# The first query's parts: three transposed and copied instead of four, the fourth slot filled by a second store

## The edit

The transposed tile `q0_t` holds three slots (high, low, middle). TensorE makes six transposes instead of eight, ScalarE copies 768 columns instead of 1024. The sync queue stores those three slots, and then stores the high slot a second time into the fourth slot in DRAM. Each store counts 16 on the same semaphore, so the waits on it go by 32 a batch.

```diff
-        q0_t = sb("q0_t", [P, SLOTS, D], BF16)
+        q0_t = sb("q0_t", [P, PARTS, D], BF16)
...
                 sp.wait_ge(q0_copied, b + 1)
                 plain(sp)
-                sp.dma_start(q0_parts[b], q0_t[:, :, :].rearrange("p t c -> p (t c)")).then_inc(q0_parts_out, 16)
+                sp.dma_start(q0_parts[b, :, 0:PARTS * D], q0_t[:, :, :].rearrange("p t c -> p (t c)")).then_inc(q0_parts_out, 16)
+
+                sp.dma_start(q0_parts[b, :, PARTS * D:SLOTS * D], q0_t[:, Q_HI, :]).then_inc(q0_parts_out, 16)
...
-                free, stored_ = b - 1, b * 16 + 16
+                free, stored_ = b - 1, b * 32 + 32
...
-                for slot, part in enumerate(Q_PARTS):
+                for slot, part in enumerate(Q_PARTS[:PARTS]):
...
                 act.wait_ge(q0_turned, b + 1)
-                act.wait_ge(q0_parts_out, b * 16)
-                act.copy(q0_t[:, :, :].rearrange("p t c -> p (t c)"), ps_t_bf[:, 0:SLOTS * D]).then_inc(q0_copied, 1)
+                act.wait_ge(q0_parts_out, b * 32)
+                act.copy(q0_t[:, :, :].rearrange("p t c -> p (t c)"), ps_t_bf[:, 0:PARTS * D]).then_inc(q0_copied, 1)
```

## The computation

```python
x = x + _L0_xattn_ref(_layernorm(x), ctx_2048, ctx_2048)   # 16 heads of 16, causal
x = x + _L0_ffn_ref(_layernorm(x), ...)                    # linear + top-2 LoRA experts
x = x + _L1_xattn_ref(_layernorm(x), ctx_2048, ctx_2048, gamma)   # 8 heads, 256 queries of 16
x = x + _L1_ffn_ref(_layernorm(x), w1, w2, gamma)          # quantised MLP with gelu
```

```python
scores = jnp.einsum('bhqd,bhkd->bhqk', q, kj) * SCALE
```

## Baseline

| | before |
|---|---|
| median of 3 runs | 427.17 us |
| lowest, highest | 426.69, 431.12 us |
| profiled execution, its own time | 426.11 us |
| its span | 424.2 us |
| PE busy | 320.4 us (76%) |
| DVE busy | 319.1 us (75%) |
| ACT busy | 266.5 us (63%) |
| POOL busy | 231.6 us (55%) |
| chain that ended last, by engine | PE 33%, DVE 23%, DMA 16%, issue 11%, SPq 10% |

### Profiler output for the unedited kernel

How to read it: one execution, slowest core, us unless ns; L and a number is a source line. 1 busy time by engine, 2 the same in 40 slices (tenths; PEclk the granted TensorE clock), 3 DMA queues, 4 the chain that set the end, 5 groups by cost and what they waited for, 6 DMA issues and landing times.

```text
span 424.2 us, 10040 instructions
## 1 busy us (share of the span) xinstructions
PE 320.4 (76%) x3010; PEld 195.6 (46%) x3010; DVE 319.1 (75%) x854; ACT 266.5 (63%) x501; POOL 231.6 (55%) x449
## 2 busy tenths in 40 slices
PE   0135295687799798999989999998767567766784
PEld 0023153454465475655655666565334233444453
DVE  6142343768999789998988989997685456999993
ACT  2123153463577797787777777686365348988993
POOL 6265276675757667676756765234513102677654
PEclk9999776986989999999999999999697679689999
DMA  3645765886547738757757666624341300001111
GB/s 99 203 121 168 221 187 122 268 219 163 148 115 214 210 101 214 198 147 213 192 170 207 161 207 188 151 64 91 77 111 39 88 13 2 0 28 37 39 39 62
DMA packets 73134, 56.16 MB, mean 132 GB/s; under 512 B 5376, under 2 KB 62592, under 8 KB 73088
## 3 DMA queue, kind: packets, MB, share of 16 engines
q1 hardware_dynamic: 68896, 50.87, 43.6%
q10 hardware_dynamic: 4192, 4.73, 3.9%
HBM read 36.45 MB, written 18.87 MB: 130 GB/s over the span
## 4 chain that ended last, share of the span: by engine, by line
PE 33%; DVE 23%; DMA 16%; issue 11%; SPq 10%; POOL 3%; ACT 2%; ACTq 0%; DVEq 0%; POOLq 0%
DMA q<-max_t 9%; DVE max L1590 5%; PE ps_st L1084 5%; PE ps_s L1069 5%; PE ps_u L1114 4%; DMA q_parts<-q_t 4%; SPq L613 3%; DVE amax L1973 3%; PE ps_st L1051 3%; SPq L614 3%; PE ps_st L1055 3%; PE ps_ff L1184 3%; PE ps_u L1098 2%; DVE hq_t L2010 2%; DMA k<-k_parts 2%
## 5 line engine op out<-in xcount | busy, mean ns | idle before, releaser
L1590 DVE TENSOR_REDUCE max<-ps_s 128x2 f32<-128x512 f32 (+1 forms) x192 | 126.2, 682 | 59.3 <-PE ps_s L1037 35.2
L1349 ACT ACTIVATE p<-ps_st 128x512 f32<-128x512 f32 x128 | 72.3, 596 | 22.3 <-PE ps_st L1084 20.9
L1069 PE MATMUL ps_s<-k,q 96*128 96x256 bf16 x256 | 51.4, 285 | 15.2 <-issue 9.2
L1339 ACT ACTIVATE p<-ps_st 128x512 f32<-128x512 f32 x64 | 38.2, 598 | 33.9 <-PE ps_st L1055 33.0
L1084 PE MATMUL ps_st<-q,k 98*128 98x256 bf16 x256 | 49.3, 290 | 7.5 <-DMA q<-max_t 3.6
L895 POOL TENSOR_SCALAR var<-mv 128x1 f32<-128x1 f32 x32 | 7.2, 225 | 65.0 <-DVE mv L1679 44.0
L1051 PE MATMUL ps_st<-mask_k,ident_bf 128*128 128x512 bf16 x64 | 27.2, 424 | 17.8 <-DMA q<-max_t 17.7
L1114 PE MATMUL ps_u<-p,v 128*32 128x256 f32 x512 | 38.1, 417 | 1.7 <-issue 1.7
L1353 ACT ACTIVATE xh<-xs,shift,rstd 128x256 f32<-128x256 f32 (+1 forms) x32 | 19.1, 596 | 29.3 <-POOL shift L911 22.2
L1069 PEld LDWEIGHTS ps_s<-k,q 96*128 96x128 bf16 x256 | 20.2, 100 | 34.9 <-issue 22.3
L1033 PE MATMUL ps_s<-mask_q,ident_bf 128*128 128x512 bf16 x64 | 26.1, 407 | 8.4 <-DMA k<-k_parts 8.4
(11 more groups left out here) (148 smaller groups left out, 804.0 us busy)
## 6 DMA issues: line engine op xcount, KB each, us to landing
k_parts<-k_split SPq DMA_DIRECT2D x16, 512.0 KB, 3.7
q<-q_parts SPq DMA_DIRECT2D x32, 256.0 KB, 3.9
k<-k_parts SPq DMA_DIRECT2D x32, 256.0 KB, 3.6
kv_in<-in_kv SPq DMA_DIRECT2D x16, 256.0 KB, 3.5
q_parts<-q_t SPq DMA_DIRECT2D x16, 256.0 KB, 3.5
q<-q_parts SPq DMA_DIRECT2D x32, 128.0 KB, 3.8
k<-k_parts SPq DMA_DIRECT2D x32, 128.0 KB, 3.5
q_parts<-q_split SPq DMA_DIRECT2D x16, 256.0 KB, 2.6
```

The lines of the kernel that those rows point to most:

```text
L1069: last = pe.matmul(out_[:, f * D:(f + 1) * D], q1[0:STK, odd, h * D + f * P:h * D + (f + 1) * P], k1[0:STK, odd, h * D:(h + 1) * D], start ...
L1339: act.activation(p0[:, g, :], ps_st[bank_of(ST_BANKS, f"s0t{g}")][:, :], ACT.Exp, scale=SCALE).then_inc(exp0_done[g], 1)
L1349: act.activation(p1[:, h, :], ps_st[bank_of(ST_BANKS, f"s1t{h}")][:, :], ACT.Exp, scale=SCALE).then_inc(exp1_done[h], 1)
L1590: dve.tensor_reduce(out_, src, AX.X, ALU.max, negate=True).then_inc(done, 1)
```

## On the chip

The kernel became slower by 1.0%.

A forecast was written before the change was run, and what follows sets the result against it. Mid-span, PE, DVE and the sync queue were taken to set the pace in turn, some 16 us a batch. 427.2 - 2.0 (transposes, copy) + 4.0 (added issue, landing) = 429.2 us; predicted 429.0 us, range 423.5 to 435.0.

The forecast's parts named there:

- the removal: Two of eight PE transposes and a quarter of the ScalarE copy go: -1.5 us and -0.5 us, together -2.0 us.
- the addition: Sync queue: one more 372 ns issue, and a later landing for the query load; 0.4 us in ten batches, +4 us.
- the short copy: ScalarE copy, 0.25 us less a batch, ends long before the sync queue gets to the store; worth only -0.5 us.
- The step that failed: Query load also waits for the second store, landing later than the one store by about the issue; within the +4 us.
- The strongest other side: Sync queue slack hides the added issue, transposes and copy count fully: 5.8 us gained, 421.5 us; faster by over 1%: 0.13.

The follow-up runs named there:

- the addition alone: Kernel before, with eight transposes and the full copy, but three slots and then the fourth stored by two sync queue issues: 431.4 us, ratio 1.0144.
- the removal alone: Kernel before with six transposes and the 768-column copy, one four-slot store, fourth slot zeroed once and never refreshed: 425.26 us, ratio 0.9922.

## Review

### Why the prediction was right in direction and short in size

**The main cause.** The added issue on the sync queue made the kernel slower, and not the bytes or the landing of the second store. An issue of 256 bytes alone, at that place in the order of the queue, that nothing waits for until the end, took the kernel before to 1.0115 of its time (1.0041 to 1.0189). The changed kernel with its second store issued by ScalarE stood at 1.0006 (0.9954 to 1.0058), against 1.0097 with the sync queue. The issue takes 0.43 us of the queue, about half a microsecond with what goes before it, once a batch, between the store of the query's parts and the transfers behind it: the key/value load, the keys' store, the query load and the rows of maxima that PE needs for its scores.

**How it reached PE.** The half microseconds did not simply add up. Where the queue waits for the landing of the parts, the issue takes the place of waiting, and over fifteen batches the distance from the store to the first attention's max rows summed to 90.8 us before and 91.4 us after. What differs most is one transfer at 80 us, while the pipeline fills: the max rows of the first attention left the queue no later than before, but closer behind the larger transfers (3.84 us behind the 512 KB store of the keys, before 5.50 us), and took 6.54 us to land in place of 3.20. PE waited 3.97 us for them in place of 0.62, and the next store of query parts began 2.7 us later. The other three kernels that measured 1.0109 or more show this too (landing in 6.03 to 6.43 us), and the two that measured 1.0006 and 0.9922 don't (4.14 and 3.65 us). That is one execution of each kernel, and no run moved these transfers alone, so it is a strong sign and not a proof. The sum of PE's waits for these rows goes the same way, 17.2 to 17.7 us in the kernels without the loss and 22.7 to 27.2 us in those with it, but it is no exact measure: with the 256-byte issue put at a pause of the queue it was 22.9 us, at a ratio of only 1.0057. TensorE's granted clock does not explain the loss: its mean over the executions was 0.922 of full speed with the 256-byte issue behind the store, and 0.920 in the kernel before beside it.

**What held.** The prediction said that the issue comes in between transfers on the chain, that the bytes stay the same, that the removal is worth about 2 us and the addition more, and that the sum is a small loss: 429.0 us, in a range of 423.5 to 435.0 us. Measured were 431.14 us, within the range and on the forecast side. The Trainium skill, page "Perfetto Trace Analysis", section "DMA Optimizations", says that balancing the DMAs over the engines that can issue them may help where the generation of descriptors is the bottleneck. That moving one issue to ScalarE helped agrees with it (1.0006 against 1.0097); whether descriptor generation was the limit, no run here shows.

**The terms that were mis-sized.** The sum forecast +2.0 us, and measured were +4.1 us by the ratio (427.3 x 0.0097; by the interval +3.2 to +5.1 us). The prediction took the addition as 0.4 us in ten of sixteen batches, +4 us. With the addition alone the kernel took 1.0144 of its time, about +6.2 us (by the interval +2.1 to +10.3 us). The removal was taken as -2.0 us; alone it measured 0.9922, about -3.3 us (-1.0 to -5.6 us). Each term lies within its interval, so the runs show that the sum was too small but not for certain which term. One size was clearly too low: the queue lost 0.48 us a batch in the unrolled iterations and 0.49 to 0.55 us in the loop, where moves between registers come first, and not the 0.37 to 0.4 us of the bare issue. And the form of the sum, a fixed price in ten batches, is not what the traces show: from the sixth store of query parts to the sixteenth the changed kernel took 172.4 us and the kernel with the removal alone, which had no loss, 171.3 us; by the sixth store it was already 4.1 us behind that kernel. The late landing of the max rows had no term. That the total was forecast on the right side is owed to the issue; that it came out near is in part luck.

**A reading that did not hold.** The prediction said that the short copy ends long before the queue gets round to the store, so that its part is worth little. The trace of the kernel before has the queue waiting for that copy (us in total, times, longest):

```profile
SPq L601 <- ACT q_t L1410: 36.8, 6, 11.0
```

These are the stores of the first five batches and of the seventh, where the pipeline fills. In the other ten batches it did not wait for it. The copy became 0.21 us shorter (1009 to 795 ns), where the prediction had 0.25. What the copy gave and what the transposes gave, no run took apart.

**The step that failed.** The prediction had the second store land later than the one store by about the issue, and the query load wait for that. The landing stayed at 3.5 us behind the first issue (0.41 + 3.1), and the queue's wait for it fell from 14.0 to 7.9 us. The landing runs on while the queue issues, so less of it is left to wait for. With the query load waiting for the one store as before, and only an issue of 256 bytes added, the loss was there (1.0115) while the queue's wait for the landing fell as well, to 10.6 us.

**The strongest other side** was that the queue has slack in most batches, and that the change then gains 5.8 us (by that sum 421.4 us; 421.5 was written). It has slack: 43.4 us of waiting for PE's last scores in 14 batches, ahead of the second keys' load, and 14.0 us of waiting for the landing of the parts, of which 6.1 us were gone after the change. The added issue did hide there in part. What the argument had no place for is that an issue also moves transfers closer together. Moving the second store a little along, behind the second attention's max rows, did not help (1.0109), where the query load then waited for its landing, 20.6 us in 16 batches. The same 256-byte issue placed just ahead of the pause gave 1.0057 (1.0011 to 1.0103), with a median of 427.48 us against 427.96 us for the kernel before beside it; that leaves open whether it is free there.

**What stays open.** The kernel with ScalarE as issuer did not clearly reach the 0.9922 of the removal alone. How the loss divides between the late landing at 80 us and the delays of the later batches was not taken apart, and no run moved that one transfer alone.

### What to carry to other kernels

Look at the queue that issues the transfers, and not only at its share of waiting: here it waited for tens of microseconds, and one issue more a batch still cost 1%. Splitting one store in two to save a quarter of a copy lost. Price such an issue by the distance between its neighbours' starts (here 0.50 us), not by the duration of its own row (0.37 us). Then ask of each batch whether the issue is hidden by a wait, and whether it brings a small transfer that the busy engine needs closer behind large ones; compare the traces store by store, from the first batch on, as the loss need not lie where the pipeline is full. A cheap probe is an issue of a few bytes that nobody waits for; and if the second store is needed, let an engine with idle time issue it.

### What the runs showed of the hardware

The time of an issue hardly follows the size: 292 ns for 256 bytes from one partition, 372 ns for 192 KB and the same 372 ns for 256 KB, but 432 ns for 64 KB in rows of 512 bytes. The same 64 KB issued by ScalarE took 368 ns. These are medians; the longest issue of the one store took 1166 ns in the kernel before, and that of the first store 1482 ns in the changed kernel.

The time to land of one small transfer was not fixed: the same 4 KB of max rows, at the same place of the order, landed in 3.20 us when the 512 KB store of the keys had been issued 5.50 us before the rows, and in 6.54 us when it had been issued 3.84 us before them. In all eight traces a gap of 5.2 us or more went with 3.2 to 4.1 us, and a gap of 4.2 us or less with 6.0 to 6.5 us; the trace with a gap of 4.95 us had 4.38 us. The Trainium skill, page "DMA: Bandwidth & Descriptors", section "Issuing engines are not separate DMA queues", says that issuing from several engines saves only the time to initiate a DMA, "which is usually small relative to the DMA itself". The trace agrees on the size, 0.43 us against a landing of 3.1 us, and yet in this kernel that small part was the one that cost.
